# A two-layer attention kernel on eight cores: the dummy matmuls of layer 1 left out

## The chip, the cores and the metric

The kernel runs on the 8 cores of one Trainium2 chip, in one launch. No core talks to another; each has its own inputs and writes its own rows of the output. The metric is the device time of the slowest core in microseconds (us). In the rows, PE is TensorE's matmuls, PEld its weight loads, DVE VectorE, ACT ScalarE, POOL GpSimd, and SP the engine that issues the DMAs.

## The reference

x has 2 batches of 1024 rows of 256 values, ctx 2 batches of 77 rows of 192. Cut to what matters:

```python
def layer0(x, y):                       # y = ctx
    q = heads(ln(x) @ Wq); k, v = heads(ln(y) @ Wkv)        # 16 heads of 16
    o = softmax(q @ k.T / 4) @ v
    x = x + merge(o) @ Wproj + bproj
    return x + gelu(ln(x) @ W1 + b1) @ W2 + b2              # 1024 hidden

def layer1(x, ctx):
    h = ln(x); x = x + mha(h, h, sa_w...)                   # self-attention, 1024 keys
    h = ln(x); x = x + mha(h, ctx, ca_w...)                 # cross-attention, 77 keys
    h = ln(x); return x + gelu(h @ mlp_w1.T + b1) @ mlp_w2.T + b2

out = layer1(layer0(x, ctx), ctx)
```

## The kernel before, in words

Every core owns 256 rows of one batch (OWN) and gets the batch's 1024 rows rotated so that its own come first. Layer 0 and the keys and values of layer 1's self-attention are computed for all 1024 rows on every core; the rest of layer 1 for the 256 own rows only. Each engine's program is written out by hand in its own block, and engines wait for each other through counted semaphores. Operands of full precision are split into a high and a low part, and one product is then three matmuls (split_mm, L353 to L355). TensorE's program issues its matmuls in the order in which they are written.

The order on TensorE from the end of layer 0 on:

- Layer 0's MLP ends (pe_m2, L404 to L408). Then come the steps of the self-attention, STEPS1 from -9 to 34. In pe_self_step a step issues two score blocks for the row maxima (pe_self_smax, L520, for DVE's reduction at L939), four score matmuls for the exponentials (L535) and eight value matmuls (L561). Steps before 0 have the maxima alone. In between stand the transposes of the norm of the second 512 rows (pe_norm_transposes, L345) and their two key projections (pe_item 8 and 9 behind steps -5 and -4, six 128x512 matmuls each).
- Behind the self-attention: the transposes of its output (L322), the output projection (pe_project, 12 matmuls), the norm's transposes (L345), the query projection (pe_group_q, 2 x 6 matmuls), the cross-attention in four groups over eight steps (scores L353 to L355 with 308 columns, transposes L604, values L616, back transposes L625), and once more transposes (L322), output projection, norm transposes (L345), and the last MLP (pe_m1, pe_m2).
- Between these, DVE adds the projection to X (L815), takes the norm's statistics (L765, L768), POOL computes the reciprocal deviation (L983, L986), DVE normalises (L775), TensorE transposes, and ACT and DVE split the result (L637, L786, L793).

The dummies are matmuls whose result nobody reads. pe_warm(n) (L326 to L330) issues n matmuls of 128x512 in bf16 into PSUM bank 6, pe_warm_bank(n, bank) (L332 to L336) n of 128x256 into a given bank. Neither waits for nor signals a semaphore; they are in the program order of TensorE only. Layer 0 calls pe_warm_bank at four places (WARM, L1683). Layer 1 calls pe_warm with 3 behind each of the steps -8 to -2 (L1278), 6 behind the last step (L1295), 4 behind the output transposes (L1298), 14 behind the output projection (L1300), 8 behind the norm transposes (L1303), 4 behind the query projection (L1306), 5, 14 and 8 at the same places of the second projection and norm (L1320 to L1324), and pe_warm_bank with 2, 5 and 7 in the last three of the cross-attention's steps (L1317, WARM2 at L1685).

Of the kernel before, what the change touches and what calls it, by code (L numbers as in the profile page):

```python
# [70 lines left out]
def build(nc, x_d, ctx_d, w_d, wm_d, wc_d, cols_d, rows_d, out_d):  # L71
    es = ExitStack()
    with es:
        def sb(name, shape, dt):
            return es.enter_context(nc.sbuf_tensor(name, shape, dt))
# [18 lines left out]
        KSC = sb("KSC", [P, HEADS, L], BF16)  # L94
# [11 lines left out]
        identb = sb("identb", [P, P], BF16)  # L106
# [12 lines left out]
        PS = es.enter_context(nc.psum_tensor("PS", [P, 8, 512], F32))  # L119
# [198 lines left out]
        def pe_transposes(f, cts=range(CT)):  # L318
            src = XA[:, f.xa]
            for ct in cts:  # L320
# [1 line left out]
                    last = nc.tensor.transpose(PS[:, f.banks + ct, t * P:(t + 1) * P],  # L322
                                               src[:, t, ct * P:(ct + 1) * P], identf[:])
                last.then_inc(f["tr"].sem, 1)

        def pe_warm(n):  # L326

            for _ in range(n):
                nc.tensor.matmul(PS[:, 6, :], identb[:], KSC[:, :, :].rearrange("p h n -> p (h n)")[:, 0:512],  # L329
                                 start=True, stop=True)  # L330

        def pe_warm_bank(n, bank):  # L332

            for _ in range(n):
                nc.tensor.matmul(PS[:, bank, 0:2 * P], identf[:].bitcast(BF16)[:, 0:P], identf[:].bitcast(BF16),  # L335
                                 start=True, stop=True)  # L336

        def pe_norm_transposes(pe, f):
            src = XA[:, f.xa]
            for ct in range(CT):  # L340
                for t in range(f.n):
                    if ct == 0:

                        pe.wait_ge(*f["xn"].at(t + 1))
                    last = nc.tensor.transpose(PS[:, f.banks + ct, t * P:(t + 1) * P],  # L345
                                               src[:, t, ct * P:(ct + 1) * P], identf[:])
                last.then_inc(f["tr"].sem, 1)
# [10 lines left out]
        def pe_item(pe, k):  # L358
            f, blk, m, _, n, bank, _ = ITEMS[k]

            pe.wait_ge(*f["xl"].at(CT))

            pe.wait_ge(*split["w_low"].at(blk + 1))
            split_mm(PS[:, bank, 0:n], [(wsq(WH, blk, ct, m * P, P), wsq(WL, blk, ct, m * P, P),
                                         XTH[:, f.slot, ct, 0:n], XTL[:, f.slot, ct, 0:n]) for ct in range(CT)]
                     ).then_inc(it["mm"].sem, 1)
# [817 lines left out]
        @block.tensor  # L1184
        def _(pe):
            pe.wait_ge(s_const, 3)
            pe_warm_bank(WARM[0], 3)
            pe.wait_ge(*cxn["c_n"].at(1))
            pe_context(pe, 0, 6, "tr")
            pe_warm_bank(WARM[1], 3)  # L1190
            pe_norm_transposes(pe, A0[0])
            pe_context(pe, 0, 6, "k")
            pe_warm_bank(WARM[2], 3)
            pe_item(pe, 0)
            pe_item(pe, 1)
            pe_context(pe, 0, 6, "v")
            pe_norm_transposes(pe, A0[1])
            pe_warm_bank(WARM[3], 0)
            join(pe, cx[0], "c_v c_r")
            pe_item(pe, 2)  # L1200
            pe_item(pe, 3)

            pe.wait_ge(s_identb, 1)
            join(pe, cst, "c_stack")
            join(pe, cx[0], "c_v")
            for s in range(C0.steps):
                if s == 1:

                    pe.wait_ge(*it["res"].at(4))
                pe_cross_step(pe, C0, s)  # L1210
                if s == 8:
                    pe.wait_ge(*C0["t_used"].at(C0.turn["out", 3] + 1))
                    pe.wait_ge(*C0["maxed"].at(C0["maxed"].total))
                    pe_transposes(P0[0])
                if s == 9:
                    pe_project(pe, P0[0], WB_P0, 2)

                    join(pe, P0[0], "xl")
                    pe_context(pe, 1, 0, "tr")
                if s == 10:  # L1220
                    pe_context(pe, 1, 0, "k")
                if s == 11:
                    pe_norm_transposes(pe, M0[0])

                    join(pe, C0, "exped")
                    pe_context(pe, 1, 5, "v")

            pe.wait_ge(*C0["t_used"].at(C0.turn["out", 7] + 1))

            join(pe, cx[1], "c_r c_v")  # L1230
            pe_transposes(P0[1])
            for i in range(NC * HB):
                c = i // HB
                if i % HB == 0:
                    join(pe, M0[c], "xl")
                    pe.wait_ge(*split["w_low"].at(WB_W2))
                pe_m1(pe, F0, i, M0[c].slot, CH)
                if i == 1:
                    pe_project(pe, P0[1], WB_P0, 0)
                if i == 4:  # L1240
                    join(pe, pj[id(P0[1])], "pev")
                    pe_norm_transposes(pe, M0[1])
                if i >= 2:
                    if i - 2 == 4:
                        pe.wait_ge(*split["w_low"].at(WB_SK))
                    pe_m2(pe, F0, i - 2, TPC)
                if i == 11:
                    join(pe, M0[1], "xl")
                    pe_norm_transposes(pe, A1[0])
                if i == 12:  # L1250
                    join(pe, A1[0], "xl")
                    pe_item(pe, 4)
                    pe_item(pe, 5)
                if i == 13:
                    pe.wait_ge(*it["res"].at(5))
                    pe_item(pe, 6)
                    pe.wait_ge(*it["res"].at(6))
                    pe_item(pe, 7)
                if i >= 14:

                    pe.wait_ge(*it["res"].at(i - 7))
                    pe_values(pe, 0, i - 14, i - 14)
            pe_m2(pe, F0, NC * HB - 2, TPC)

            join(pe, vj[0], "vcopied")
            for s in EARLY1:
                pe_self_step(pe, s)
            pe_m2(pe, F0, NC * HB - 1, TPC)
            for s in STEPS1[len(EARLY1):]:
                if s == STEPS1[len(EARLY1)]:  # L1270

                    join(pe, F0, "mev")
                if s == 0:

                    pe.wait_ge(*C1["maxed"].at(2 * LEAD))
                pe_self_step(pe, s)
                if s < -1:
                    pe_warm(3)  # L1278
                if s == P1_HALF:

                    pe.wait_ge(*C1["osummed"].at(NQ // 2))
                    join(pe, C1, "maxed")
                    pe_transposes(P1, [0])
                if s == A1_TR + 1:
                    join(pe, F0, "gelu")
                    pe_norm_transposes(pe, A1[1])
                if s in A1_MM:
                    join(pe, A1[1], "xl")
                    pe_item(pe, 8 + A1_MM.index(s))
                if s in A1_V:  # L1290
                    i = A1_V.index(s)
                    pe.wait_ge(*it["res"].at(9 + i))
                    pe_values(pe, 1, i, 2 + i)

            pe_warm(6)  # L1295
            join(pe, C1, "osummed")
            pe_transposes(P1, [1])
            pe_warm(4)  # L1298
            pe_project(pe, P1, WB_SO, 2)
            pe_warm(14)  # L1300
            join(pe, P1, "xl")
            pe_norm_transposes(pe, A2)
            pe_warm(8)  # L1303
            pe_group_q(pe, 0)
            pe_group_q(pe, 1)
            pe_warm(4)  # L1306
            for s in range(NG + 4):
                if s < NG:
                    pe_group_scores(pe, s)
                if 0 <= s - 2 < NG:  # L1310
                    pe_group_transposes(pe, s - 2)
                if 0 <= s - 4 < NG:
                    pe_group_back(pe, s - 4)
                if 0 <= s - 3 < NG:
                    pe_group_values(pe, s - 3)

                pe_warm_bank(WARM2[s], 0)  # L1317
            join(pe, G2, "g_out")
            pe_transposes(P2)
            pe_warm(5)  # L1320
            pe_project(pe, P2, WB_CO, 2)
            pe_warm(14)
            pe_norm_transposes(pe, M1)
            pe_warm(8)  # L1324
            join(pe, M1, "xl")
            join(pe, split1, "w_low")
            join(pe, pj[id(P2)], "pev")
            for i in range(HB):
                pe_m1(pe, F1, i, M1.slot, OWN)
                if i >= 2:  # L1330
                    pe_m2(pe, F1, i - 2, OT)
            pe_m2(pe, F1, HB - 2, OT)
            pe_m2(pe, F1, HB - 1, OT)
# [348 lines left out]

WARM = (36, 10, 18, 30)  # L1683

WARM2 = (0,0,0,0,0,2,5,7)  # L1685

SPLIT1 = (14, 17, 18, 21, 22, 25, 26, 28)

A1_TR, A1_MM, A1_V = -7, (-5, -4), (1, 3)
# [54 lines left out]
```

## Time and profile before

| | us |
|---|---|
| median of 3 runs | 284.23 |
| the three runs | 284.23, 282.60, 284.26 |
| the profiled execution | 282.47 |
| its span on the slowest core (core 5) | 280.7 |
| its span on the fastest core (core 3) | 273.5 |

The profile shows one execution. The rows are of core 5 unless a group says otherwise, and their times count from the start of that core's span. The clock in the rows is the share of TensorE's full speed that the throttle granted: 1.00 or 0.50.

### The profile page before, as it was taken

To read this page: it belongs to the slowest core of one execution; us is meant where nothing else is said; L and a number is where in the kernel's file an instruction comes from. 1 tells how busy PE (TensorE), PEld (TensorE's weight loads), DVE (VectorE), ACT (ScalarE), POOL (GpSimd) and SP (SyncE) were. 2 spreads that over 40 slices of the span, in tenths; PEclk is the share of its full clock that TensorE was granted. 3 is DMA by queue.
4 is the path that set the end of the run, shared out by engine and by line. 5 is a ranking of instruction groups with operands and counts; after the bars stand their busy time and mean duration, and the time that the engine had idled before them with its cause. 6 is when DMAs were issued, how large, how long until landed. Compare 5 with 4: busy or idle time off the path is not lost.

```text
span 280.7 us, 4846 instructions; the slowest of 8 cores (273.5 to 280.7 us)
## 1 busy us (share of the span) xinstructions
PE 244.9 (87%) x1740; PEld 164.3 (59%) x1740; DVE 156.7 (56%) x332; ACT 138.4 (49%) x266; POOL 110.5 (39%) x180
## 2 busy tenths in 40 slices
PE   7599544998995999999997797999999888899895
PEld 5477342444563889997896252644444444766494
DVE  0484453245375475485536887477884356773532
ACT  1336302547764537446652324577878721353162
POOL 5127646644427039963011213251397843000300
PEclk9759975559998899999999997999999999999999
DMA  6983685604500000000283942434400000000001
GB/s 124 305 279 87 143 232 164 184 12 146 155 0 4 12 0 2 0 0 5 84 193 102 226 113 91 134 102 156 177 3 3 3 0 0 2 2 0 0 4 37
DMA packets 11059, 23.06 MB, mean 82 GB/s; under 512 B 2670, under 2 KB 7867, under 8 KB 10331
## 3 DMA queue, kind: packets, MB, share of 16 engines
q1 hardware_dynamic: 11035, 22.75, 29.3%
q8 instruction: 14, 0.23, 0.3%
q14 instruction: 10, 0.08, 0.1%
HBM read 18.58 MB, written 3.92 MB: 80 GB/s over the span
## 4 chain that ended last, share of the span: by engine, by line
PE 62%; DVE 12%; DMA 10%; ACT 5%; issue 5%; POOL 3%; SPq 2%; DVEq 0%; ACTq 0%; POOLq 0%
PE PS L353 7%; PE PS L354 6%; PE PS L355 6%; PE PS L561 5%; PE PS L535 4%; PE PS L452 4%; PE PS L477 3%; DMA PARTS<-weights_mlp 3%; PE PS L520 3%; PE PS L405 3%; PE PS L404 3%; PE PS L408 3%; PE PS L345 3%; DMA STK<-q_parts 3%; DMA X<-x 2%
## 5 line engine op out<-in xcount | busy, mean ns | idle before, releaser
L939 DVE TENSOR_REDUCE nmax<-PS 128x1 f32<-128x512 f32 x64 | 41.2, 685 | 14.0 <-PE PS L520 13.8
L733 ACT ACTIVATE PTG<-PS 128x512 f32<-128x512 f32 x64 | 34.8, 598 | 6.2 <-PE PS L535 5.9
L819 DVE TENSOR_TENSOR GHL<-PTG,GHL 128x512 fp32r<-128x512 f32 (+1 forms) x24 | 17.3, 719 | 25.1 <-ACT GHL L683 25.1
L353 PE MATMUL PS<-XTH,WH 128*128 128x512 f32 (+1 forms) x72 | 27.4, 380 | 3.1 <-DVE XTL L793 3.1
L983 POOL TENSOR_SCALAR var_eps<-mv 128x4 f32<-128x4 f32 (+1 forms) x8 | 2.1, 268 | 65.2 <-DVE mv L768 65.2
L354 PE MATMUL PS<-XTH,WL 128*128 128x512 f32 (+1 forms) x72 | 26.1, 363 | 0.0
L355 PE MATMUL PS<-XTL,WH 128*128 128x512 f32 (+1 forms) x72 | 26.0, 362 | 0.0
L535 PE MATMUL PS<-QS,STK 115*128 115x256 bf16 x128 | 23.8, 279 | 2.1 <-DVE nmax L939 2.1
L520 PE MATMUL PS<-STK,QS 112*128 112x512 bf16 x64 | 23.8, 393 | 1.7 <-DVE X L827 1.5
L700 ACT ACTIVATE PTG<-PS 77x512 f32<-77x512 f32 x32 | 17.3, 592 | 14.2 <-PE PS L452 14.0
L867 DVE TENSOR_REDUCE nmax<-PS 128x8 f32<-128x616 f32 x16 | 12.4, 797 | 18.3 <-PE PS L466 18.1
L561 PE MATMUL PS<-PTG,VWT 128*32 128x256 f32 x256 | 20.9, 398 | 1.6 <-ACT OS L690 1.2
L678 ACT ACTIVATE PTG<-PS,colv 128x512 f32<-128x512 f32 (+1 forms) x24 | 14.8, 618 | 13.4 <-PE PS L355 12.6
L1012 POOL TENSOR_TENSOR WL<-VWT,WH 128x512 fp32r<-128x512 f32 x15 | 20.8, 1383 | 1.3
L329 PE MATMUL PS<-KSC,identb 128*128 128x512 bf16 x84 | 20.6, 379 | 0.0
L404 PE MATMUL PS<-WH,GHL 128*128 128x256 f32 x80 | 20.5, 284 | 0.0
L405 PE MATMUL PS<-WL,GHL 128*128 128x256 f32 x80 | 20.2, 284 | 0.0
L999 POOL TENSOR_TENSOR X<-X,rowv 128x256 f32<-128x256 f32 x22 | 17.3, 811 | 4.9 <-DVE XA L775 4.9
L683 ACT CAST GHL<-PTG 128x512 fp32r<-128x512 f32 (+1 forms) x24 | 13.2, 551 | 11.4 <-PE PS L408 10.9
L535 PEld LDWEIGHTS PS<-QS,STK 115*128 115x128 bf16 x128 | 10.7, 99 | 13.6 <-ACT PTG L733 4.0
L353 PEld LDWEIGHTS PS<-XTH,WH 128*128 128x128 f32 x72 | 14.2, 197 | 6.6 <-DVE XTL L793 3.3
L335 PE MATMUL PS<-identf 128*128 128x256 bf16 x108 | 16.3, 315 | 1.5 <-POOL identf L1574 1.5
(145 smaller groups left out, 527.6 us busy)
## 6 DMA issues: line engine op xcount, KB each, us to landing
STK<-q_parts SPq DMA_DIRECT2D x8, 384.0 KB, 5.4
STK<-k_parts SPq DMA_DIRECT2D x8, 384.0 KB, 5.0
VWT<-weights SPq DMA_DIRECT2D x4, 512.0 KB, 4.0
PARTS<-weights_mlp SPq DMA_DIRECT2D x1, 2048.0 KB, 8.3
VWT<-weights SPq DMA_DIRECT2D x1, 1792.0 KB, 15.5
q_parts<-PARTS SPq DMA_DIRECT2D x12, 128.0 KB
k_parts<-PARTS SPq DMA_DIRECT2D x12, 128.0 KB
QS<-q_parts SPq DMA_DIRECT2D x4, 384.0 KB, 7.0
```

What stands on the lines that cost most here:

```text
L329: nc.tensor.matmul(PS[:, 6, :], identb[:], KSC[:, :, :].rearrange("p h n -> p (h n)")[:, 0:512], start=True, stop=True)
L353: nc.tensor.matmul(out, lh, rh, start=(k == 0), stop=False)
L354: nc.tensor.matmul(out, ll, rh, start=False, stop=False)
L355: last = nc.tensor.matmul(out, lh, rl, start=False, stop=(k == n - 1))
L404: nc.tensor.matmul(PS[:, 4 + t, 0:D], gh, w2(WH, h), start=(h == 0), stop=False)
L405: nc.tensor.matmul(PS[:, 4 + t, 0:D], gh, w2(WL, h), start=False, stop=False)
L520: nc.tensor.matmul(PS[:, smax_bank(m), :], QS[0:SK, c, QUAD * q + i, t * P:(t + 1) * P], STK[0:SK, c, QUAD * q + i, :], start=True, stop=T ...
L535: last = nc.tensor.matmul(PS[:, st_bank(s, e), (i % 2) * OWN:(i % 2 + 1) * OWN], STK[0:SKM, c, QUAD * q + i, kt * P:(kt + 1) * P], QS[0:SK ...
L561: last = nc.tensor.matmul(PS[VW * i:VW * i + VW, 6, 0:OWN], VWT[:, KPC * cv + kv, QUAD * qv + i, :], PT[:, (2 * (s - 1) + i // 2) % EXPS, ...
L733: nc.scalar.activation(PT[:, k % EXPS, :], PS[:, st_bank(s, e), :], ACT.Exp, scale=SCALE).then_inc(C1["exped"].sem, 1)
L939: nc.vector.tensor_reduce(nmax1[:, c, q, j:j + 1], PS[:, smax_bank(m), :], AX.X, ALU.max, negate=True).then_inc(C1["maxed"].sem, 1)
L1012: nc.gpsimd.tensor_tensor(WL[:, out, :], raw, WH[:, out, :].bitcast(F32), ALU.subtract).then_inc(st["w_low"].sem, 1)
```

## The change

All calls of pe_warm and the one call of pe_warm_bank in layer 1 go, with the function pe_warm and the tuple WARM2. The four calls of pe_warm_bank in layer 0 stay.

```diff
--- before.py
+++ after.py
@@ -323,12 +323,6 @@
                                                src[:, t, ct * P:(ct + 1) * P], identf[:])
                 last.then_inc(f["tr"].sem, 1)
 
-        def pe_warm(n):
-
-            for _ in range(n):
-                nc.tensor.matmul(PS[:, 6, :], identb[:], KSC[:, :, :].rearrange("p h n -> p (h n)")[:, 0:512],
-                                 start=True, stop=True)
-
         def pe_warm_bank(n, bank):
 
             for _ in range(n):
@@ -1274,8 +1268,6 @@
 
                     pe.wait_ge(*C1["maxed"].at(2 * LEAD))
                 pe_self_step(pe, s)
-                if s < -1:
-                    pe_warm(3)
                 if s == P1_HALF:
 
                     pe.wait_ge(*C1["osummed"].at(NQ // 2))
@@ -1292,18 +1284,13 @@
                     pe.wait_ge(*it["res"].at(9 + i))
                     pe_values(pe, 1, i, 2 + i)
 
-            pe_warm(6)
             join(pe, C1, "osummed")
             pe_transposes(P1, [1])
-            pe_warm(4)
             pe_project(pe, P1, WB_SO, 2)
-            pe_warm(14)
             join(pe, P1, "xl")
             pe_norm_transposes(pe, A2)
-            pe_warm(8)
             pe_group_q(pe, 0)
             pe_group_q(pe, 1)
-            pe_warm(4)
             for s in range(NG + 4):
                 if s < NG:
                     pe_group_scores(pe, s)
@@ -1314,14 +1301,10 @@
                 if 0 <= s - 3 < NG:
                     pe_group_values(pe, s - 3)
 
-                pe_warm_bank(WARM2[s], 0)
             join(pe, G2, "g_out")
             pe_transposes(P2)
-            pe_warm(5)
             pe_project(pe, P2, WB_CO, 2)
-            pe_warm(14)
             pe_norm_transposes(pe, M1)
-            pe_warm(8)
             join(pe, M1, "xl")
             join(pe, split1, "w_low")
             join(pe, pj[id(P2)], "pev")
@@ -1682,8 +1665,6 @@
 
 WARM = (36, 10, 18, 30)
 
-WARM2 = (0,0,0,0,0,2,5,7)
-
 SPLIT1 = (14, 17, 18, 21, 22, 25, 26, 28)
 
 A1_TR, A1_MM, A1_V = -7, (-5, -4), (1, 3)
```

## Rows read from the trace of the kernel before

**Rows 1.** Cores: span and mean granted clock of the slowest one.
```profile
core 5: 280.7 us, clock 0.927
```

**Rows 2.** The page's 40 slices of the span, in tenths: TensorE and its clock.
```profile
PE   7599544998995999999997797999999888899895
...
PEclk9759975559998899999999997999999999999999
```

**Rows 3.** The page's costliest groups: the dummies of both forms.
```profile
L329 PE MATMUL PS<-KSC,identb 128*128 128x512 bf16 x84 | 20.6, 379 | 0.0
...
L335 PE MATMUL PS<-identf 128*128 128x256 bf16 x108 | 16.3, 315 | 1.5 <-POOL identf L1574 1.5
```

**Rows 4.** Timeline behind the self-attention: start, us, engine, work, [idle before, releaser].
```profile
231.30 3.20 PE L329 MATMUL PS<-KSC,identb 128*128 128x512 bf16 x14
...
234.92 0.78 PE L345 MATMUL PS<-identf,XA 128*128 128x128 f32 x4 [0.43 <-DVE XA L775]
...
235.53 1.89 PE L329 MATMUL PS<-KSC,identb 128*128 128x512 bf16 x8
...
237.94 0.39 PE L353 MATMUL PS<-XTH,WH 128*128 128x256 f32 x1 [0.51 <-DVE XTL L793]
...
239.52 0.48 DVE L1549 SCALAR_TENSOR_TENSOR GHL<-PS,colv,GHL 128x256 fp32r<-128x256 f32 x1 [1.64 <-ACT GHL L1429]
...
258.73 3.20 PE L329 MATMUL PS<-KSC,identb 128*128 128x512 bf16 x14
...
265.38 0.39 PE L353 MATMUL PS<-XTH,WH 128*128 128x256 f32 x1 [0.51 <-DVE XTL L793]
```

**Rows 5.** Stretches, core 5: length, busy PE, PEld, DVE, ACT, POOL, clock, DMA.
```profile
38.40:62.20 23.80, 18.93 (x128) 9.49 (x129) 9.97 (x18) 8.53 (x16) 13.14 (x34) 0.50 0.47 136
...
89.60:92.90 3.30, 2.99 (x11) 2.76 (x12) 0.55 (x2) 0.91 (x2) 0.42 (x1) 0.50 0.14 21
...
171.50:174.80 3.30, 3.30 (x18) 1.06 (x15) 2.74 (x4) 2.05 (x4) 0.00 (x0) 0.50 0.22 71
174.90:280.60 105.70, 96.11 (x810) 57.85 (x809) 60.80 (x124) 57.52 (x125) 34.55 (x60) 1.00 0.13 41
```

**Rows 6.** The chain that ended last: start, us, engine, tile, line, count.
```profile
91.88 0.43 PE PS L353
...
164.12 0.65 PE PS L329 x3
...
230.15 0.12 PE PS L354
...
239.63 0.88 PE PS L329 x4
```

**Rows 7.** Timeline of core 5: transposes of layer 0's second norm.
```profile
89.91 1.97 PE L322 MATMUL PS<-identf,XA 128*128 128x128 f32 x8 [3.30 <-DVE XA L884]
```

**Rows 8.** The same transposes on core 6.
```profile
83.18 1.09 PE L322 MATMUL PS<-identf,XA 128*128 128x128 f32 x8 [3.31 <-DVE XA L884]
```

**Rows 9.** Stretches, core 0, columns as in rows 5.
```profile
84.10:90.80 6.70, 5.93 (x18) 5.06 (x19) 1.97 (x5) 2.36 (x4) 0.88 (x1) 0.50 0.11 17
...
158.50:168.10 9.60, 8.34 (x29) 4.37 (x29) 6.65 (x12) 2.50 (x4) 1.80 (x2) 0.82 0.33 84
```

**Rows 10.** Timeline of core 5: the first scores of the self-attention.
```profile
170.83 0.39 PE L535 MATMUL PS<-QS,STK 115*128 115x256 bf16 x2 [2.05 <-DVE nmax L939]
```

**Rows 11.** Stretch, core 2, columns as in rows 5.
```profile
158.50:168.10 9.60, 7.14 (x31) 3.67 (x29) 8.27 (x14) 2.63 (x5) 2.68 (x4) 1.00 0.30 81
```

**Rows 12.** Core 0, key projections and scores: ns min/median/max, first to last start.
```profile
L353 PE MATMUL PS<-XTH,WH x4: 397/525/628, 158.8 to 163.6; 128*128 128x512 f32 x4
...
L535 PE MATMUL PS<-QS,STK x128: 270/273/421, 169.2 to 222.8; 115*128 115x256 bf16 x128
```

**Rows 13.** The same on core 2.
```profile
L353 PE MATMUL PS<-XTH,WH x4: 395/432/579, 159.4 to 162.7; 128*128 128x512 f32 x4
...
L535 PE MATMUL PS<-QS,STK x128: 270/273/284, 168.2 to 220.3; 115*128 115x256 bf16 x128
```

## The prediction

> **What bounds the kernel now.** I read the cores first, then the slices of TensorE and its clock, then the costliest groups, then the chain of waits, and last the timeline of the stretches in which the removed matmuls run. The slowest core spans 280.7 us; the profiled execution took 282.47 us, so some 1.8 us lie around the span and the change does not touch them [rows 1]. The slices show TensorE busy almost everywhere in the second half and its clock at full speed there, with low slices in the first half only [rows 2]. That busy share is partly made: 84 matmuls of line 329, 20.6 us in the records, compute nothing [rows 3], and 14 more come from line 335 in layer 1 (108 in all, of which layer 0 keeps 36+10+18+30 = 94).
>
> The question is therefore what each dummy stands beside. In layer 1, after the self-attention, TensorE is not what the core waits for in the stretches that hold dummies: a layer norm runs through DVE, POOL, DVE again, four transposes and ACT, and the matmuls wait for that. Fourteen dummies start at 231.30 and take 3.20 us, and still TensorE idles 0.43 us before the transposes at 234.92, until DVE has written XA. Eight start at 235.53 and TensorE idles 0.51 us more before the query projection at 237.94, until XTL is there. Fourteen at 258.73 fill the same wait of the last layer norm, and the last MLP starts at 265.38 [rows 4]. So nearly all dummies lie inside waits that remain without them. What they do is keep the engine running, and the clock is at 1.00 from 174.9 us to the end of the span [rows 5]. What bounds the last MLP is TensorE itself: the slice before the last, 266.7 to 273.7 us, is at 9 tenths [rows 2].
>
> **What the removal gives back.** Two groups stand on the chain of waits ahead of real work: three dummies, 0.65 us, before the second half of the self-attention's last key projection, and four, 0.88 us, before the first group scores [rows 6]. Of the second group only part counts, for the scores also need QLO, whose first half starts at 239.52 and takes 0.48 us [rows 4], so it is ready at 240.00, and the dummies end at 239.63 + 0.88 = 240.51. That is 0.65 + 0.51 = 1.16 us, if nothing else changes. All others are hidden by the waits named above, and I cost them at nothing. No DMA, no semaphore and no other engine's instruction is in the change, so no queue is moved past anything.
>
> **What it takes away.** Layer 0 shows what the clock does in such waits when nothing fills them. Before its second layer norm's transposes TensorE idled 3.30 us for DVE. The eight transposes then took 1.97 us; on core 6 the same eight took 1.09 us [rows 7, 8]. The granted clock was 0.50, the 1.2 of its two levels 1.2 and 2.4 GHz, from 89.6 to 92.9 on core 5 and from 84.1 to 90.8 on core 0, with 2.99 and 5.93 us of TensorE work in it [rows 5, 9]. Later core 5 idled 2.05 us for DVE's maxima before the self-attention's first scores at 170.83 [rows 10], and 171.5 to 174.8 ran at 0.50 [rows 5]. The waits that the change empties are about as long (231.5 to 234.9, 235.7 to 237.9, 258.9 to 262.3) with four transposes between them, so I expect 0.50 by the end of each.
>
> The price of slow work: a 128x512 matmul takes 0.43 us on the chain in the slow stretch, and a 128x256 one takes 0.12 us at full clock [rows 6]; half of 0.43 is 0.215, so each 256-column matmul loses 0.10 us (estimate), and a transpose (1.97 - 1.09)/8 = 0.11 us. Now the terms, for the slowest core:
>
> (a) Key projections before the self-attention. Core 0 ran part of this stage slow (mean clock 0.82) and core 2 none (1.00) [rows 9, 11]. From the first projection matmul to the first scores core 0 took 169.2 - 158.8 = 10.4 us, core 2 168.2 - 159.4 = 8.8 us [rows 12, 13]. The difference, 1.6 us, includes the three dummies of the chain at the slow clock, twice 0.65 = 1.3 us, which go. So 0.3 us if the slow stretch is as long as core 0's; if all twelve 512-column matmuls are slow, it is 12 x 0.20 = 2.4 us, less the 0.65 us given back, 1.75 us. I take 1.0.
> (b) Start of the self-attention: core 5 pays its slow stretch already, so 0; a core without one would pay up to half of 3.30 us, 1.65.
> (c) Output projection of the self-attention, 12 matmuls x 0.10 = 1.2 us if the clock falls before it, 0 if just behind it; I take 1.0, as the wait ahead of it holds only two pairs of transposes.
> (d) Four transposes of the second norm, three of them on the path: 0.35.
> (e) Query projection and first group scores: six matmuls before the first half is ready, 0.6; six scores of 308 columns at 308/256 x 0.10 = 0.12 each, 0.7; less 0.51 given back: 0.8. Behind that DVE takes over, with its maxima and subtractions, so the rest of the groups only shifts.
> (f) Output projection of the cross-attention, as (c), but with more matmuls of the groups shortly ahead of it: 0 to 1.2, taken at 0.7.
> (g) Four transposes of the third norm: 0.35.
> (h) The last MLP, which TensorE bounds: half of the slow work before the clock is back, 2.99/2 = 1.5 to 5.93/2 = 3.0; I take 2.0, nearer to core 5's.
>
> Sum: 1.0 + 0 + 1.0 + 0.35 + 0.8 + 0.7 + 0.35 + 2.0 = 6.2 us. On the profiled execution's 282.47 this is 288.7; on the median of the runs shown, 284.23, it is 290.4. The profiled one is a low draw, so I take the middle between, 289.6.
>
> The Trainium skill, TensorE: Matmul & The Clock Gate, section "Loop structure matters more than you think", says that VectorE copying results out of PSUM between matmuls doesn't break PE warmth, and puts the loss on long waits for DMA. By that rule the waits emptied here, all for DVE, POOL and ACT, would cost nothing and the sum would be the gain alone, the first rival. This trace differs from it: the 3.30 us wait that cooled layer 0 ended on DVE [rows 7].
>
> **Rivals.** First, the other side: the clock stays at 1.00 without the dummies, and what decides is that they stood ahead of real work, 0.65 + 0.51 = 1.16 us off the chain. The time is 283.35 (the middle of the two base times) less 1.16, 282.2: not slower. For it: 105.70 us at 1.00 behind 174.9, with the dummies [rows 5]. Against it: both falls in waits for DVE. It decides from the point where the granted clock in 231 to 278 never drops.
>
> Second, only the longest waits cool the array: the clock falls behind the output projections, not ahead of them. Terms (c) and (f) go, 6.2 - 1.7 = 4.5, 287.9. For it: the waits ahead of those projections are short and cut by transposes. Against it: the 2.05 us wait sufficed on core 5.
>
> Third, the clock comes back late. In layer 0's cross-attention core 5 stayed at 0.50 from 38.4 to 62.2, with TensorE busy 18.93 of 23.80 us [rows 5]. If the self-attention or the groups do the same, each further stretch like the one at 171.5 costs up to half of its 3.30 us, and three of them 4.9 us: 283.35 + 6.2 + 4.9 = 294.5. Against it: the self-attention at 171.5 recovered after a single one.
>
> **How the numbers follow.** The forecast has 0.60, the first rival 0.08, the second 0.20, the third 0.12. The predicted time is the forecast's, 289.6 us. Its own spread, from the ends of (a), (b), (c), (f) and (h), is some 2.5 us to either side. The range of 286.3 to 293.5 reaches down over most of the second rival and up into the third, and leaves out the first and the larger part of the third. About 1% (2.8 us) is what a measurement here can tell from no change. Slower by more than that: nearly all of the forecast and of the third, 0.71, and three quarters of the second, 0.15, together 0.86. Within 1%: most of the first and the rest of the second, 0.12. Faster by more: 0.02.
>
> **What would show it.** Right: no rows of line 329's kind; a clock of 0.50 in the layer norms behind the self-attention and the cross-attention, on every core; 0.22 us instead of 0.12 per matmul in the query projection; the last MLP longer by 1.5 to 3.0 us; DVE, ACT and POOL rows of the layer norms unchanged in length; layer 0 unchanged. Wrong: the clock at 1.00 through 278 us (first rival); full-speed output projections (second); a slow clock deep in the self-attention or in the last groups (third); or a loss that lies in waits between other engines and not in TensorE's rows, which would refute the whole reading.

## The result and the profile after

The kernel without layer 1's dummies takes 292.0 us (median of 4 runs, 291.46 to 293.02) where the one before takes 284.25 (4 runs, 282.6 to 284.48): a ratio of 1.029 [1.0243, 1.0337], 7.75 us slower. That is the direction predicted and inside the range, 2.4 us above the predicted 289.6. A second set of runs of the same kernel later gave 1.0347 [1.0287, 1.0406].

In the profiled execution the span of the slowest core is 290.1 us instead of 280.7 [rows 1]. First the cores, the slowest and the fastest, then the 40 slices of the page:

```profile
core 3: 290.1 us, clock 0.871
...
core 7: 279.6 us, clock 0.897
```

```profile
PE   7599455989996999999985759999899545874595
...
PEclk9759965599997999999996587999999975997589
```

The clock line carries the result. Before, its second half was 9 but for a single 7, at the start of the self-attention [rows 2]; now it has three dips (a slice is 290.1 / 40 = 7.25 us, and the first slice is number 1): 6, 5, 8, 7 in slices 22 to 25, around the key projections and the start of the self-attention; 7, 5 in slices 33 and 34, behind the self-attention; and 7, 5, 8 in slices 37 to 39, from the second output projection on. The stretches of core 3, columns as in rows 5 with the DMA rate in GB/s at the end, give them their lengths:

```profile
154.90:168.40 13.50, 9.91 (x26) 5.80 (x27) 9.65 (x22) 3.41 (x6) 2.03 (x6) 0.50 0.69 167
...
175.30:178.70 3.40, 3.40 (x19) 1.91 (x19) 1.64 (x3) 1.34 (x3) 0.00 (x0) 0.50 0.08 27
178.80:233.20 54.40, 49.33 (x456) 23.39 (x454) 35.26 (x68) 38.88 (x86) 29.92 (x52) 1.00 0.23 75
233.40:236.70 3.30, 2.93 (x12) 2.64 (x12) 0.21 (x2) 0.00 (x0) 0.00 (x0) 0.50 0.00 0
...
240.20:246.90 6.70, 4.46 (x19) 3.85 (x19) 2.37 (x7) 2.02 (x4) 1.41 (x2) 0.50 0.00 0
247.00:264.00 17.00, 12.61 (x135) 9.68 (x134) 11.60 (x23) 8.38 (x16) 0.00 (x0) 1.00 0.00 1
264.10:277.60 13.50, 7.88 (x36) 7.04 (x35) 5.10 (x13) 3.30 (x7) 2.31 (x4) 0.50 0.01 2
277.80:290.00 12.20, 8.91 (x75) 8.71 (x73) 3.31 (x8) 4.80 (x11) 0.00 (x0) 1.00 0.06 21
```

Where core 5 before had 105.70 us at 1.00 up to the end of its span [rows 5], core 3 now runs 3.40, 3.30, 6.70 and 13.50 us of that part at 0.50. In each of these the matmuls are the same and take longer. The timeline of core 3 shows what stands ahead of them, in the order of [rows 4]:

```profile
158.09 2.20 PE L339 MATMUL PS<-identf,XA 128*128 128x128 f32 x8 [1.00 <-DVE XA L769]
...
233.62 0.58 PE L347 MATMUL PS<-WH,XTH 128*128 128x256 f32 x1 [0.92 <-DVE XTL L787]
...
240.03 1.13 PE L339 MATMUL PS<-identf,XA 128*128 128x128 f32 x4 [3.47 <-DVE XA L769]
243.40 0.58 PE L347 MATMUL PS<-XTH,WH 128*128 128x256 f32 x1 [2.24 <-DVE XTL L787]
243.78 0.41 PE L348 MATMUL PS<-XTH,WL 128*128 128x256 f32 x1
...
263.94 0.32 PE L347 MATMUL PS<-WH,XTH 128*128 128x256 f32 x1
264.06 0.41 PE L348 MATMUL PS<-WH,XTL 128*128 128x256 f32 x1
...
269.35 1.22 PE L339 MATMUL PS<-identf,XA 128*128 128x128 f32 x4 [3.38 <-DVE XA L769]
272.81 0.58 PE L347 MATMUL PS<-XTH,WH 128*128 128x256 f32 x1 [2.24 <-DVE XTL L787]
```

The idle times that the dummies had filled stand open: 3.47 us ahead of the norm's transposes at 240.03 (0.43 behind 3.20 us of dummies before), 2.24 ahead of the query projection at 243.40 (0.51 behind 1.89 before). They end on the same DVE instructions as before, so nothing was gained by emptying them; the wait is about as long (3.47 us where 3.20 + 0.43 stood), and the four transposes behind it take 1.13 us instead of 0.78, the first matmul 0.58 instead of 0.39.

The chain that ended last shows the price of one slow matmul of 256 columns in a row of them:

```profile
235.92 0.21 PE PS L347
...
244.62 0.21 PE PS L348
...
276.60 0.21 PE PS L348
```

0.21 us, where the chain before had 0.12 [rows 6].

The next table is worked out from the start times of the instructions: the time from the first start of one step to the first start of the next, for (b) and (h) to the end of the last instruction named, mean over the eight cores, in the profiled execution of each kernel.

| step | before | after | change | predicted |
|---|---|---|---|---|
| norm's eight transposes to first key projection | 4.71 | 4.96 | +0.25 | none |
| (a) key projection to first scores | 9.11 | 10.13 | +1.0 | 1.0 |
| (b) first scores to last back transposes | 55.91 | 56.62 | +0.7 | 0 |
| (c) output transposes, output projection, up to the norm's transposes | 6.52 | 7.75 | +1.2 | 1.0 |
| (d) norm transposes to query projection | 3.02 | 3.30 | +0.3 | 0.35 |
| (e) query projection, scores, groups | 17.29 | 18.36 | +1.1 | 0.8 |
| (f) output transposes, second output projection, up to the norm's transposes | 7.04 | 8.33 | +1.3 | 0.7 |
| (g) norm transposes to last MLP | 3.11 | 3.46 | +0.35 | 0.35 |
| (h) last MLP | 11.85 | 13.90 | +2.1 | 2.0 |
| sum | | | +8.3 | 6.2 |

Layer 0 ends at 148.0 us (mean) instead of 147.3 with the same code, from 144.4 to 151.3 us on the eight cores before and from 143.3 to 152.1 after. Which core is slowest depends on that spread; the loss does not.

While experiments 5 to 8 ran, some cores, mostly two of one die, had a lower clock in many executions of every kernel, the one before among them; the ratios leave these executions out, and experiment 5 has no ratio.

### The profile page after: what moved, and what is told of

Read it like the earlier page. It is cut to its first block, busy times and chain, and to the rows that moved or that the text cites. A ratio compares the mean times of both kernels' runs of the same rounds, so it can differ in the third digit from the quotient of the medians.

```text
span 290.1 us, 4650 instructions; the slowest of 8 cores (279.6 to 290.1 us)
## 1 busy us (share of the span) xinstructions
PE 235.4 (81%) x1642; PEld 163.4 (56%) x1642; DVE 156.1 (54%) x332; ACT 138.4 (48%) x266; POOL 110.5 (38%) x180
## 4 chain that ended last, share of the span: by engine, by line
PE 55%; DMA 15%; DVE 12%; ACT 6%; issue 5%; SPq 4%; POOL 2%; DVEq 0%; ACTq 0%; POOLq 0%
PE PS L347 7%; PE PS L348 6%; PE PS L349 6%; PE PS L555 4%; DMA q_parts<-PARTS 4%; PE PS L529 4%; PE PS L514 3%; DMA PARTS<-weights_mlp 3%; PE PS L471 3%; PE PS L339 3%; PE PS L446 3%; DMA X<-x 2%; DMA QS<-q_parts 2%; DVE XTL L787 2%; PE PS L399 2%
## 5 line engine op out<-in xcount | busy, mean ns | idle before, releaser
L347 PE MATMUL PS<-XTH,WH 128*128 128x512 f32 (+1 forms) x72 | 30.1, 419 | 7.5 <-DVE XTL L787 7.5
L348 PE MATMUL PS<-XTH,WL 128*128 128x512 f32 (+1 forms) x72 | 28.4, 395 | 0.0
L349 PE MATMUL PS<-XTL,WH 128*128 128x512 f32 (+1 forms) x72 | 28.1, 390 | 0.0
L514 PE MATMUL PS<-STK,QS 112*128 112x512 bf16 x64 | 24.6, 408 | 3.7 <-DVE X L821 1.5
L347 PEld LDWEIGHTS PS<-XTH,WH 128*128 128x128 f32 x72 | 16.0, 222 | 10.7 <-DVE XTL L787 7.2
L339 PE MATMUL PS<-identf,XA 128*128 128x128 f32 x56 | 11.7, 350 | 8.3 <-DVE XA L769 8.3
L349 PEld LDWEIGHTS PS<-XTL,WH 128*128 128x128 f32 x72 | 15.9, 221 | 2.4
```

The costliest lines, as they stand in the source:

```text
L347: nc.tensor.matmul(out, lh, rh, start=(k == 0), stop=False)
L348: nc.tensor.matmul(out, ll, rh, start=False, stop=False)
L349: last = nc.tensor.matmul(out, lh, rl, start=False, stop=(k == n - 1))
L514: nc.tensor.matmul(PS[:, smax_bank(m), :], QS[0:SK, c, QUAD * q + i, t * P:(t + 1) * P], STK[0:SK, c, QUAD * q + i, :], start=True, stop=T ...
```

## The experiments

The first four leave layer 0 as it is and put dummies back into layer 1 of the changed kernel (the function pe_warm and the tuple WARM2 come back with them; those lines are left out here). The theory: each stage pays for its own emptied waits, through the clock alone.

**1. Only the late dummies** (from the last cross-attention steps to the last MLP).

```diff
+                pe_warm_bank(WARM2[s], 0)
             join(pe, G2, "g_out")
             pe_transposes(P2)
+            pe_warm(5)
             pe_project(pe, P2, WB_CO, 2)
+            pe_warm(14)
             pe_norm_transposes(pe, M1)
+            pe_warm(8)
```

> The changed kernel with only the late dummies back: 2, 5 and 7 in the last steps of the cross-attention, 5, 14 and 8 around its output projection and the last norm. Theory (each stage pays for its own slow clock): the changed kernel's 292.0 us less the late stage's share, which its trace gives as about 0.3 for the transposes and start of the projection, 1.1 for the projection, 0.35 for the norm's transposes and 2.05 for the last MLP, 3.7 in all, so 288.3 (287 to 289.5); the MLP takes 11.85 us again, and the clock is 0.50 in the key projections and in the norm behind the self-attention as before. Rival (one early fall costs everything behind it, through the order of the work): still 291 to 292, although the clock is up at the end.

Measured: 287.2 us (286.04 to 288.64), the kernel before, run beside it, 283.13 (7 runs), ratio 1.0126 [1.0065, 1.0188]. The MLP takes 11.85 us again, the two parts of (f), split at the start of the projection, take 1.96 + 5.08 us (before 1.96 + 5.07), while the steps ahead are as slow as in the changed kernel (key projection to scores 10.55; the last part of (c), from the projection to the norm's transposes, 6.27 where the kernel before has 5.16). The stretches of core 7, columns as above:

```profile
230.80:247.70 16.90, 10.15 (x40) 8.84 (x41) 6.36 (x16) 2.40 (x5) 2.31 (x4) 0.50 0.00 0
247.90:285.30 37.40, 32.69 (x276) 25.27 (x274) 18.84 (x42) 16.33 (x34) 2.31 (x4) 1.00 0.02 7
```

The middle stage is at 0.50 for 16.90 us; from the groups on the clock holds at 1.00 to the end, through the very norm at which the changed kernel fell.

**2. Only the middle dummies** (behind the self-attention up to the group scores).

```diff
+            pe_warm(6)
             join(pe, C1, "osummed")
             pe_transposes(P1, [1])
+            pe_warm(4)
             pe_project(pe, P1, WB_SO, 2)
+            pe_warm(14)
...
             pe_norm_transposes(pe, A2)
+            pe_warm(8)
...
+            pe_warm(4)
```

> The changed kernel with only the middle dummies back: 6, 4, 14, 8 and 4 between the self-attention and the cross-attention's scores. Theory: less 1.2 for the self-attention's output projection, 0.35 for the norm's transposes and 1.0 for the query projection and the first group scores, so 292.0 - 2.6 = 289.4 (288 to 291); the late stage falls again and the last MLP takes 13.6 to 14.4 us. Rival (early fall costs all): 291.5 to 292.5.

Measured: 289.65 us (288.27 to 290.28), 1.0222 [1.0161, 1.0283]. The last part of (c) takes 5.16 us, (d) 3.02, query projection to scores 2.22, scores to transposes 15.07: as before. The MLP takes 13.59 and the last part of (f) 6.16, as in the changed kernel. Core 1:

```profile
180.10:262.00 81.90, 74.22 (x658) 40.65 (x657) 52.02 (x103) 49.29 (x106) 32.23 (x56) 1.00 0.16 50
262.10:275.60 13.50, 7.88 (x36) 7.05 (x35) 5.09 (x13) 3.13 (x7) 2.31 (x4) 0.50 0.00 1
```

**3. Only the early dummies** (three behind each of the steps -8 to -2).

```diff
                 pe_self_step(pe, s)
+                if s < -1:
+                    pe_warm(3)
```

> The changed kernel with only the early dummies back: 3 behind each of the steps -8 to -2 of the self-attention. Theory: less 0.25 for the transposes of the second half's norm, 1.0 for the key projections and 0.7 for the start of the self-attention, so 292.0 - 1.95 = 290.0 (288.5 to 291.5); middle and late stages as in the changed kernel. The three gains together are then 8.2 us, which gives back 283.8 of the kernel before. Rival (early fall costs all): 284 to 286, with the middle and late stages as slow as in the changed kernel's rows made good by nothing, which the rows would contradict.

Measured: 288.79 us (287.37 to 289.15), 1.0185 [1.0126, 1.0244], 1.2 us under the expected middle, less than the 1.7 us to either side that the interval allows. Key projection to scores takes 9.17 us and the step of the norm's transposes 4.71 again; everything behind is slow (MLP 13.68). Core 4:

```profile
90.80:169.20 78.40, 71.84 (x437) 58.66 (x437) 49.34 (x98) 37.49 (x62) 31.20 (x38) 1.00 0.28 70
...
227.40:244.30 16.90, 10.27 (x41) 8.97 (x42) 6.44 (x15) 2.39 (x5) 2.31 (x4) 0.50 0.00 0
```

The three together: against 283.13 the kernels lose 3.6, 6.3 and 5.2 us (ratio less 1, times 283.13). Each lacks two of the three parts, so half of their sum, 7.5 us, is the whole, and the measured whole is 7.75. The parts come out at early (3.6 + 6.3 - 5.2) / 2 = 2.3, middle 1.3 and late 4.0 us. The intervals are 1.7 us to either side, so these times alone don't settle the split: late and early differ by 5.2 - 3.6 = 1.6 us, less than an interval. The stage table, from the profiles, gives 2.0 early, 2.6 in the middle and 3.8 late, and has the late part the largest too. That the parts add up, 7.5 against 7.75, is what the times show.

**4. All dummies of layer 1 in their places, 8 columns wide.** The rival here: it is the instructions themselves, their place in the order of TensorE's queue, that help, and not what they do to the clock.

```diff
-                nc.tensor.matmul(PS[:, 6, :], identb[:], KSC[...][:, 0:512],
+                nc.tensor.matmul(PS[:, 6, 0:8], identb[:], KSC[...][:, 0:8],
...
-                pe_warm_bank(WARM2[s], 0)
+                for _ in range(WARM2[s]):
+                    nc.tensor.matmul(PS[:, 0, 0:8], identb[:], KSC[...][:, 0:8],
+                                     start=True, stop=True)
```

> The kernel before with all 98 dummies of layer 1 in their places, but 8 columns wide and not 512 or 256. Theory (what counts is that the dummies keep TensorE's array at work, so that its clock stays up): the clock falls as in the changed kernel, 291 to 293 us. Rival (the instructions themselves matter, by pacing TensorE's program or keeping its queue from running dry): 283 to 286 us.

Measured: 291.21 us (290.04 to 291.92), 1.0277 [1.0227, 1.0328], the time of the changed kernel. Core 2, its stretches and its timeline:

```profile
229.00:246.00 17.00, 10.59 (x69) 9.97 (x70) 6.34 (x17) 2.39 (x5) 2.31 (x4) 0.50 0.00 1
...
259.70:276.70 17.00, 10.76 (x71) 10.14 (x70) 5.85 (x15) 4.13 (x10) 2.31 (x4) 0.50 0.00 0
```

```profile
233.79 0.58 PE L329 MATMUL PS<-KSC,identb 128*128 128x8 bf16 x14
...
237.46 1.14 PE L345 MATMUL PS<-identf,XA 128*128 128x128 f32 x4 [3.09 <-DVE XA L775]
```

Fourteen such dummies take 0.58 us, 3.09 us of the wait stay empty, and the clock is at 0.50 as without any. The rival falls.

**5. The two groups on the chain taken out of the kernel before**, all others kept: what the prediction called given back.

```diff
-                if s < -1:
+                if s < -1 and s != -4:
                     pe_warm(3)
...
-            pe_warm(4)
+            pe_warm(1)
             for s in range(NG + 4):
```

> The kernel before without the two groups of dummies that stood ahead of real work on its chain: the three behind step -4, and three of the four before the group scores. Theory (the term given back): the clock stays up, because the work around them is dense, and 0.5 to 1.1 us come off: the query projection to the first scores 0.45 us shorter, the key projections to the self-attention's first scores up to 0.65 us shorter; 283.1 becomes 282.3. Rival (every dummy is needed): the clock falls more often in the key projections and the time is the same or up to 1.5 us longer.

The time is not settled, as there is no ratio. The profile answers instead. On cores with a clock of 1.00 there, key projection to first scores takes 8.14 us where it took 8.78: 0.64 gained, the 0.65 of the prediction. Query projection to scores falls from 2.22 to 2.12 and scores to transposes from 15.07 to 14.99: 0.19 us, where 0.51 was predicted. The chain of core 4 shows why:

```profile
236.94 0.39 PE PS L353
...
239.07 0.41 PE PS L353
240.22 0.81 DVE nmax L906
```

The first score waits for DVE's GHL now and takes 0.41 us on the chain. In the kernel before it stood right behind the dummies, on core 5 at their end, and took the 0.14 us of a score in a row:

```profile
240.51 0.14 PE PS L353
```

So of the 0.51 us that the dummies were in the way, 0.41 - 0.14 = 0.27 are lost again, and 0.24 are left, near the 0.19 measured.

**6. A part that the kernel before leaves open: eight dummies behind step -1**, ahead of the self-attention's first scores.

```diff
                     pe_warm(3)
+                if s == -1:
+                    pe_warm(8)
```

> The kernel before with 8 more dummies of 512 columns behind step -1, in the 2 us wait before the self-attention's first scores, after which six of its eight cores had a slow stretch. Theory: the slow stretch goes, and the self-attention takes 54.5 to 55.0 us on every core where six took 55.7 to 57.9; 283.1 becomes 282.0 (281 to 283). Rival (the slow stretch there costs nothing on the chain, as DVE's maxima bind): the time and the stage's length stay.

Measured: ratio 1.0027 [0.9968, 1.0087], no change that the interval can show. On six cores of the profile (4 and 5 ran at a clock of 0.81 there) the self-attention from first scores to last back transposes takes 54.5 to 55.5 us, mean 54.8 (before 54.5 to 57.9, mean 55.9), and key projection to first scores 9.5 instead of 9.1. The timeline and the line's summary (ns min/median/max, first to last start) of core 0:

```profile
170.50 1.89 PE L329 MATMUL PS<-KSC,identb 128*128 128x512 bf16 x8
...
172.72 0.39 PE L535 MATMUL PS<-QS,STK 115*128 115x256 bf16 x2 [0.32 <-DVE nmax L939]
```

```profile
L535 PE MATMUL PS<-QS,STK x128: 270/273/284, 172.7 to 224.5; 115*128 115x256 bf16 x128
```

The largest of the 128 scores is 284 ns, where a core with a slow stretch shows 421 [rows 12, 13]: the slow stretch is gone. A gain of 1.1 less 0.4 us on the mean is 0.25% of the time, less than the ratio's interval can show.

**7. Layer 0 filled in the same manner** in the kernel before.

```diff
+            pe_warm_bank(24, 5)
...
+                if s in (0, 2):
+                    pe_warm_bank((6, 0, 26)[s], 5)
...
+            pe_warm_bank(24, 4)
```

The first stands behind the first three steps of layer 0's attention work, the second behind its steps 0 and 2, the third ahead of the transposes of the second half of the rows.

> The kernel before with dummies of 256 columns in layer 0's three unfilled waits: 24 behind the last query projection, 6 and 26 behind steps 0 and 2 of the cross-attention, 24 before the second half's transposes. Theory (the price of a slow clock is the same in layer 0): the end of layer 0, which stands between 144.4 and 151.3 us on the cores of the kernel before, comes to 141 to 145 on all of them, the slow stretches between 33 and 62 us and at 84 to 93 are gone, and the time is 277 (274 to 280). Rival (the cross-attention waits for DMA and ACT, so the clock is worth little there): 282 to 284.

Measured: 280.78 us (279.15 to 283.04), ratio 0.9914 [0.9861, 0.9968]: faster, by 0.86% of 283, or 2.4 us, where 6 were expected. Layer 0 ends at 145.2 us (mean of the cores; before 147.3). Stretches of core 0 and core 7:

```profile
35.00:38.30 3.30, 3.14 (x33) 2.42 (x31) 2.57 (x4) 0.00 (x0) 0.85 (x4) 0.50 0.80 239
38.40:142.70 104.30, 99.30 (x720) 76.79 (x718) 57.15 (x120) 60.26 (x106) 52.63 (x78) 1.00 0.26 71
...
47.10:53.80 6.70, 5.74 (x38) 2.45 (x39) 1.82 (x3) 2.46 (x5) 3.00 (x7) 0.50 0.74 205
```

The fall at the second norm is gone, on all eight cores. The long one in the cross-attention, 23.80 us on core 5 before [rows 5], is shorter and not gone.

**8. Experiments 5, 6 and 7 together.**

> The last three edits together. Theory: their gains add, 0.8 + 1.1 + 6 us, 275 (272 to 278.5). Rival (less, because one of the three no longer lies on the path): above 279.

Measured: 279.13 us (276.9 to 280.88), 0.9859 [0.9759, 0.996], above the expected range of 272 to 278.5 and where the rival had it. The self-attention takes 54.5 us on two cores and 58.8 and 59.3 on cores 1 and 2, the slowest two. POOL's waits on core 2 point to a reason:

```profile
POOL WH L979 <- DMA PARTS<-weights_mlp: 9.6, 1, 9.6
```

POOL waits 9.6 us for the 2 MB of the last MLP's weights, and behind it stands POOL's work for the self-attention; on core 1 it is 9.1 us, on the cores at 54.5 about 6. The granted clock is 0.50 right behind that wait, from 199.8 to 203.1 us on core 1 and from 201.4 to 204.8 on core 2, so a slow stretch is there too, later than the one that the dummies filled. That made a rival for step (b): the length of the self-attention is set by this wait and not by the clock. The next runs tell the two apart by moving POOL's first split of these weights two steps later.

**9. The changed kernel again**, as the reference for the next three.

> The changed kernel once more, on the chip of the next three, as their reference: 291 to 293 us; from the self-attention's first scores to its last back transposes 55.9 to 57.7 us on the cores, with POOL's first split of the last MLP's weights starting 29.7 to 31.5 us behind the first scores.

Measured: 292.79 us (291.76 to 294.35), before 283.85 (15 runs), 1.0347 [1.0287, 1.0406]; the self-attention takes 55.7 to 57.3 us, mean 56.80.

**10 and 11. The changed kernel, and the one before, with the split two steps later.**

```diff
-SPLIT1 = (14, 17, 18, 21, 22, 25, 26, 28)
+SPLIT1 = (16, 17, 18, 21, 22, 25, 26, 28)
```

> The changed kernel with POOL's first split of the last MLP's weights at step 16 and not 14. Theory: the part of the loss that the prediction put at 0 (the self-attention's length, 0.7 us more in the mean) comes by way of POOL: the slow stretches delay the rows' stores, SP issues the 2 MB of weights behind them, POOL waits for their landing in front of the row maxima of a later round, and TensorE for those. Then the length falls to 55 (54.5 to 55.8) on every core in spite of the same slow stretch, and the time by 1 to 2 us against the changed kernel beside it. Rival (the slow clock itself costs the 1.2 to 3 us in TensorE's rows): the length stays at 55.9 to 57.7.

> The kernel before with the same shift. Theory: the length falls to 54.5 to 55 on every core (before 54.5 to 57.9) and the time by 0.5 to 2 us against the kernel before. Rival: no change.

Measured: the changed kernel 291.7 us (291.01 to 292.64), 1.0305 [1.0259, 1.0352]; the one before 283.78 (282.07 to 284.42), 1.0014 [0.9983, 1.0044]. POOL waits at most 0.6 us for that DMA on any core now, and yet the self-attention takes 56.1 to 57.0 us (mean 56.51) in the changed kernel and 56.1 to 56.9 (mean 56.33) in the one before. My expectation of 55 us for it failed, and neither time moved beyond its interval. Core 0 of the changed kernel with the later split:

```profile
170.30:173.60 3.30, 3.30 (x19) 1.81 (x18) 1.56 (x3) 1.27 (x3) 0.00 (x0) 0.50 0.04 12
```

```profile
L529 PE MATMUL PS<-QS,STK x128: 270/273/421, 168.6 to 222.2; 115*128 115x256 bf16 x128
```

The stretch of 3.30 us at 0.50 is still there, and still costs.

**12. Experiment 8 with the later split.**

> The trim, the fill before the self-attention, the fill of layer 0's waits and the shift together. Theory: the spread of the self-attention's length goes, which had made the slowest cores of the three edits together (58.8 and 59.3 us), so 274 to 277 us. Rival (the slowest core is set by layer 0's end): 278 to 280, as without the shift.

Measured: 280.92 us (277.58 to 282.47), 0.9848 [0.976, 0.9937], the time of experiment 8, and above both the 274 to 277 expected and the 278 to 280 of the rival. The self-attention takes 55.0 us on seven cores and 56.23 on one. Core 3:

```profile
156.60:272.00 115.40, 105.10 (x857) 61.97 (x856) 69.88 (x138) 62.17 (x133) 37.63 (x66) 1.00 0.15 45
```

```profile
L535 PE MATMUL PS<-QS,STK x128: 270/273/284, 163.6 to 215.8; 115*128 115x256 bf16 x128
```

With the later split and no slow stretch it is 55.0, with the slow stretch 56.15 (the shortest cores of experiment 11): the stretch costs 1.15 us. What is left above that in the kernel before (57.91 on core 7) is put down to the wait for the weights, 8.5 us there and 6.0 to 7.1 on the other seven cores. The slowest core is then the one whose layer 0 ends last: core 0, the slowest of experiment 12, ends it at 149.4 us, the last of the eight.

Experiments 7, 8 and 12 are faster than the kernel before, by 0.9, 1.4 and 1.5%; their intervals overlap, so the filling of layer 0 is what can be said to pay.

## Why the prediction was right, and where it was off

**What bounds.** Right. Nearly all dummies lay in waits that stay without them; the idle times ahead of the transposes and of the projections end on the same DVE instructions. The DVE and POOL work of the norms kept its length (the rstd instruction of POOL 0.71 us before and after).

**The given-back 1.16 us.** The first part is as said, 0.64 of 0.65. The second is 0.19, not 0.51 (experiment 5). The step missed that the first score behind an idle time takes 0.41 us on the chain instead of 0.14, so three dummies less ahead of the scores gave less than their own length.

**Terms (a), (c), (d), (g), (h).** Sized right within 0.2 us: 1.0, 1.2, 0.3, 0.35, 2.1 where 1.0, 1.0, 0.35, 0.35 and 2.0 were said. That (a) fits to the tenth is luck: 1.0 was a middle taken between 0.3 and 1.75, and the step takes 9.6 to 10.8 us on the cores of the changed kernel, where six cores before took 8.8 and two, slow already, 9.8 and 10.4. The price per matmul, 0.10 us worked out from half of a 512-column one, is 0.21 - 0.12 = 0.09 in the chain. In the last MLP of core 3 the slow part runs from 272.81 to 277.68, 22 matmuls, 22 x 0.09 = 2.0 us.

**Term (b), the step that failed most.** It was put at 0 because core 5 before pays its slow stretch already. The mean grew by 0.7. The stretch is on all eight cores in the changed kernel (the maximum of the 128 scores is 374 ns or more on each), while two of the eight before had none [rows 13]; the price of one is 1.15 us (experiments 10 to 12), within the 0 to 1.65 that the text named for a core without one. A mean of two cores in eight gives 0.3 of the 0.7. Which cores have the stretch varies between executions: in the five profiles with the early dummies (before, experiments 3, 5, 7 and 11) 32 of 40 cores have it (a longest score above 300 ns), in the six without or with narrow ones (the changed kernel twice, experiments 1, 2, 4 and 10) all 48.

The rest goes with POOL's wait for the weights. In the changed kernel the four cores on which it is 6.5 to 6.8 us take 55.9 to 56.4 us for the self-attention, the four on which it is 7.2 to 8.3 take 56.8 to 57.7. Core 5, the shortest of the eight, and core 0, the longest:

```profile
POOL WH L973 <- DMA PARTS<-weights_mlp: 6.5, 1, 6.5
```

```profile
POOL WH L973 <- DMA PARTS<-weights_mlp: 8.3, 1, 8.3
```

The mean of this wait is 6.7 us before and 7.2 in the changed kernel. With the wait out of the way in both kernels (experiments 10 and 11), and the slow stretch on all cores of both, the means are 56.51 and 56.33: (b) is then 0.2, near the 0 of the prediction. That the missing dummies lengthen the wait is not shown. The slowest core of one execution need not be the slowest of the next, and a cost that it "already pays" is one that others begin to pay.

**Term (f).** 1.3 instead of 0.7. On core 3 the clock fell inside this projection: the matmul at 264.06, the fifth of the twelve, takes 0.41 where the one before it took 0.32, and from the first one to the norm's transposes it is 269.35 - 263.49 = 5.86 us instead of 5.07, 0.8 more, which is the 0.7 of the prediction. On the mean of the cores that part is 1.08 longer, so most of them had it slow from further ahead, as at (c), and the 0.21 us between the output transposes and the projection comes on top. The upper end named, 1.2, was the one to take.

**Term (e).** 1.1 instead of 0.8, of which the smaller given-back part is 0.3.

**Left out.** The step from the norm's eight transposes to the key projections is 0.25 us longer; the transposes themselves take 2.20 us on core 3. Dummies stood ahead of them too, and the working started only at the projection.

**The sum.** 6.2 us predicted; 7.75 us between the medians, 8.3 in the profiles' stages. Of the 2.4 us by which the time came out higher, 0.9 is the base (283.35 against a median of 284.25), the rest, 1.5, lies in (b), (e), (f) and the eight transposes, which the two profiles put at 1.85 together.

**The rivals.** The first, that the clock stays at 1.00, is refuted by the clock line and the stretches, and what was drawn from the Trainium skill for it goes with it. The Trainium skill, TensorE: Matmul & The Clock Gate, section "Loop structure matters more than you think", has VectorE's copies out of PSUM leave PE warm in a loop whose next matmuls follow immediately. The prediction carried that over to waits in which TensorE stands still; here it stood still for 2.24 to 3.47 us on core 3, for DVE and with no DMA in the wait, and the clock was at 0.50 in these norms on all eight cores. The second, that only the longest waits cool the array, is refuted by the two output projections, slow in the changed kernel. The third, a clock that comes back late, was seen in part: on core 4 of experiment 3, whose middle has no dummies either, it stays at 0.50 for 16.90 us, through projection, norm, query projection and into the groups. But the groups hang on DVE, and from the first scores on they take 15.57 us in the changed kernel (mean of the cores) instead of 15.07, so it is not the 4.9 us of that rival.

**What stays open.** Why the clock comes back after 3.30 us in one place and after 13.50 in the next was not tried. Neither was a version with the smallest set of dummies that holds it.

## What to carry to other kernels

A matmul that computes nothing can be worth its place when it fills a wait ahead of matmuls that bound the time: look at the granted clock of the stretch behind the wait before taking one out, and charge its removal with the slow work that follows. Price it stage by stage, for the stages add up (3.6, 6.3 and 5.2 us for two parts each, 7.5 for all), and take the upper end where two waits follow each other closely. A dummy on the chain costs less than its own length if the work behind it would otherwise start from idle.

## What the runs showed of the hardware

Three things stand out that the prediction did not have. On the chain a first matmul of 256 or 308 columns behind a wait takes 0.38 to 0.41 us at a clock of 1.00 (256 columns 0.58 at 0.50), one in a row 0.12 to 0.14 (256 columns 0.21 at 0.50). Dummies of 8 columns did nothing for the clock: fourteen took 0.58 us of the wait that fourteen of 512 columns fill for 3.20 us, and with all 98 so narrow the time was 291.21 us, as without any.

And there is a third level of the clock, 0.81, which the profile of the kernel before doesn't have. In the changed kernel's profile cores 4 to 7 show it in layer 0, for 6 to 9 us at a time; in the profile of experiment 6 cores 4 and 5 show it for most of the span. The same stretch of that run on core 4 and on core 6 of the same die, columns as above:

```profile
93.80:255.40 161.60, 156.11 (x989) 102.49 (x987) 92.96 (x185) 82.10 (x156) 63.09 (x94) 0.81 0.23 61
...
93.80:255.40 161.60, 150.96 (x1114) 100.22 (x1118) 101.78 (x201) 86.48 (x168) 63.50 (x94) 0.99 0.23 61
```

Core 4's span is 289.5 us, core 6's 276.6. The Trainium skill, TensorE: Matmul & The Clock Gate, section "Seeing it yourself", tells of a limiter that takes a whole die to 13/16 of full speed once three of its cores run dense matmuls. The level agrees with the rows. The whole die has it in the changed kernel, where cores 4 to 7 are all at 0.81 from 139 to 146 us of their spans; in experiment 6 it does not, for core 6, as busy as core 4, stayed at 0.99. The result does not need it: the profile of the second set of runs of the changed kernel has no such stretch, and their time is 292.79 us.
